# Row maxima of attention scores from 64 rows of TensorE instead of 128, the two halves of the keys on the two halves of the array

## The chip, the core and the metric

The kernel runs on one core of a Trainium2 chip. The metric is device time in microseconds (us) for one execution of the program; the smaller, the better. Times are medians of several runs.

## What is computed

One transformer layer: x is normalised over its 128 features, and the result is x + attention(xn) + mixture of experts(xn). There are 4 batches of 1024 tokens; attention has 8 heads. The part that this change touches is the softmax of the attention scores:

```python
q = jnp.concatenate([q_c, q_r], axis=-1)
k = jnp.concatenate([k_c, k_r], axis=-1)
scale = 1.0 / math.sqrt(D_K + D_HR)
scores = jnp.einsum('bhsd,bhtd->bhst', q, k) * scale
attn = jax.nn.softmax(scores, axis=-1)
o = jnp.einsum('bhst,bhtd->bhsd', attn, v_c)
```

Softmax subtracts a value near the largest score of each query row, so the kernel first computes scores once only to take their row maxima, and later computes them again, with the other index on the partitions, for the exponentials.

## The kernel before

Queries and keys are brought to a common space of KD = 64 features (32 latent ones and 32 rotary ones). Each is held as a sum of two rounded parts, high and low, for matmuls on the type float32r. `k_lh` holds on its partitions 0 to 63 the low part of the keys and on 64 to 127 the high part; `k_h1` holds on 0 to 63 the high part once more, and ones on the partitions above. `q_hh` holds the high part of the queries twice, on partitions 0 to 63 and on 64 to 127; `q_l1` holds the low part and three rows of corrections (67 rows in all, QS).

**Units and blocks.** A unit u is one pair of heads by one tile of 128 keys by 512 queries; 16 units make a block (4 heads, 512 queries, all 1024 keys), and 16 blocks make the 256 units. Between blocks 7 and 8 the mixture of experts runs (39 tiles of 256 slots). The order of the work on every engine is written out by hand, slot by slot.

**A slot on TensorE** (`slot(u)` of the tensor program) issues:
- `scores(u, 0)` and `scores(u, 1)`, L1168 and L1169: two matmuls each, accumulated in one bank, for each of two heads; ScalarE takes the exponential of the 128x1024 result into `probs` (L649), with a ring of 8.
- `maxima(u + LEAD)`, L1212: a tile of 128 queries against 1024 keys, as two matmuls (c = 0 and 1) of 512 keys each, into the two banks of `mx`. VectorE reduces each of the two to one column of maxima (L989) and gives back each half with `max_done`. LEAD is 22 units, so the first 22 (those with m < LEAD) run ahead of unit 0; there VectorE reduces both halves in one instruction (L985). The last 22 slots have none.
- every fourth slot (u % 4 == 1), `add_contexts`, L1193: for two tiles of keys, four heads at a time on four groups of 32 columns of the array, in float32.
- in some slots one small piece of work in the bank `aux`: a query (L1090), biases (L1097), the transposed maxima (L1101), the output (L1135), and once a block (u % 16 == 3, with use "sums") the sums of the exponentials, L1128, again on four groups of 32 columns.

In slots with u % 4 == 1 the maxima stand behind the contexts and ahead of the scores; with u % 4 == 2 between the scores of the two heads; with u % 4 == 3 and 0 behind the scores.

**GpSimd** adds the exponentials of most units into `psum` (L483), 5 pairs of units a block in the first half and 6 in the second, so that TensorE has less to sum. `add_sums` on TensorE waits for the last of them (`pool_added`), and the first of the next block waits for `sums_ready`. In the first half GpSimd also sends the rows of tokens to the experts' slots (L499), 64 indirect transfers in all; in the second it fetches the experts' results (L522).

Two lines in `slot(u)` show the places of the maxima around the scores:

```python
if u + LEAD < UNITS and u % 4 == 2:
    maxima(u + LEAD)
...
if u + LEAD < UNITS and (u % 4 in (0, 3) or u == EXPERTS_AT + 1):
    maxima(u + LEAD)
```

Of the kernel before, what the change touches and what calls it, by code (L numbers as in the profile page):

```python
# [12 lines left out]
P = 128  # L13
# [3 lines left out]
QC = 512  # L17
# [5 lines left out]
KD = DC + DR  # L23
# [44 lines left out]
def block_of(b):  # L68

    return b // (NC * H // GROUP), b % NC, b // NC % (H // GROUP)  # L70


def ring(b, h):
    return (b * GROUP + h) % RING
# [26 lines left out]
def early_max(m):  # L101

    return NQ <= m < LEAD and m % 2 == 1
# [27 lines left out]
def moe_transformer_layer(nc, x, up, weights, wo, consts, w1, w2, out):  # L131
    with ExitStack() as ctx:
        def sb(name, shape, dt=FP32):
            return ctx.enter_context(nc.sbuf_tensor(name, shape, dt))
# [9 lines left out]
        k_lh = sb("k_lh", [P, B * S], FP32R)  # L144
        k_h1 = sb("k_h1", [P, B * S], FP32R)
# [12 lines left out]
        q_hh = sb("q_hh", [P, RING, QC], FP32R)  # L158
# [877 lines left out]
        def _(pe):  # L1036
            pe.wait_ge(up_loaded, 16)
            for i, dst in enumerate((mx[:, 0:H * UP], mx[:, QC:QC + H * UP], cx[:, 0:H * UP])):
                for h in range(H):
                    at = (i * H + h) * DK  # L1040
                    last = pe.transpose(dst[:, h * UP:(h + 1) * UP], up_w[:, at:at + DK], up_w[:, 3 * H * DK:])
# [35 lines left out]
            for h in range(H):  # L1077
                last = pe.matmul(aux[:, h * UP:(h + 1) * UP], uq3[:, h * P:(h + 1) * P],
                                 ukT[:, h * UP:(h + 1) * UP], start=True, stop=True)
# [118 lines left out]
            def maxima(m):  # L1198

                b, h, t = m // BLOCK, m % BLOCK // 4, m % 4  # L1200
                pe.wait_ge(q_high, b * GROUP + h + 1)
                if m == NQ + 1:
                    pe.wait_ge(k_low, NQ)
                    pe.wait_ge(cq_low, NQ)
                earlier = [n for n in range(m) if early_max(n) == early_max(m)]
                place = sc[1] if early_max(m) else mx
                at, q, tile = block_of(b)[0] * S, ring(b, h), slice(t * P, (t + 1) * P)
                for c in range(NC):
                    if earlier and (c == 0 or m >= LEAD):
                        n = earlier[-1]  # L1210
                        pe.wait_ge(max_done, NC * n + (c + 1 if n >= LEAD else NC))
                    last = pe.matmul(place[:, c * QC:(c + 1) * QC], q_hh[:, q, tile],  # L1212
                                     k_lh[:, at + c * QC:at + (c + 1) * QC], start=True, stop=True)
                    if m >= LEAD:
                        last.then_inc(max_ready, 1)
                if m < LEAD:
                    last.then_inc(max_ready, NC)

            def slot(u):

                if u % 4 == 1 and u > 4 and u != EXPERTS_AT + 1:
                    add_contexts(u - 2)
                if u + LEAD < UNITS and u % 4 == 1 and u != EXPERTS_AT + 1:
                    maxima(u + LEAD)
                if u >= 0 and u != EXPERTS_AT:
                    scores(u, 0)
                if u + LEAD < UNITS and u % 4 == 2:
                    maxima(u + LEAD)
                if u >= 0 and u != EXPERTS_AT:
                    scores(u, 1)  # L1230
                if u + LEAD < UNITS and (u % 4 in (0, 3) or u == EXPERTS_AT + 1):
                    maxima(u + LEAD)
                if u == EXPERTS_AT + 1:
                    pe.wait_ge(y_copied, NTILES)
                if aux_in_slot(u):
                    fill(aux_in_slot(u))
                if u < 0:
                    beside(u + LEAD)
# [62 lines left out]
            for h in range(H):  # L1301
                rows = slice(h % GROUP * DC, (h % GROUP + 1) * DC)
                at = h // GROUP * D
                pe.matmul(mx[rows, at:at + D], v2[:, h * DC:(h + 1) * DC], wo_sb[:, h, :], start=True, stop=True)
            for h in range(H):
                last = pe.matmul(mx[:, 512:512 + D], vb[:, h * P:(h + 1) * P], wo_sb[:, h, :],
                                 start=(h == 0), stop=(h == H - 1))
# [15 lines left out]
            for half in range(2):  # L1323
                pe.wait_ge(last_scaled, half + 1)
                place = aux if half == 0 else mx[:, QC:2 * QC]
                for t in range(2):
                    last = pe.matmul(place[:, t * D:(t + 1) * D], ctxn[:, (half * 2 + t) * P:(half * 2 + t + 1) * P],
                                     wvo[:, block_of(NBLOCKS - 1)[2], :], start=True, stop=True)
# [73 lines left out]
```

## Time and profile before

| what | value |
|---|---|
| median of 3 runs | 809.29 us (808.57 to 810.36) |
| the profiled execution | 810.42 us, of which the span of the core is 808.6 us |
| TensorE busy | 773.7 us (96% of the span) |
| GpSimd busy | 587.5 us (73%) |
| VectorE busy | 550.7 us (68%) |
| ScalarE busy | 407.3 us (50%) |
| mean granted TensorE clock | 0.978 of full speed |

A busy share is a mean over very unlike stages: preparation (to about 80 us), the first eight blocks of attention (to about 383 us), the experts (to about 530 us), and the last eight blocks. The start of a matmul in the trace is a record; its end is modelled, so that a row of the trace gives 0.39 us for a matmul whose successor starts 0.23 us after it. What a matmul costs is therefore read from the distances between starts. PE is TensorE's matmuls, PEld its weight loads, DVE VectorE, ACT ScalarE, POOL GpSimd. A row of busy time by stretch gives the stretch, its length, busy us (with the count of instructions) of PE, PEld, DVE, ACT and POOL, then the granted TensorE clock, the busy share of the DMA engines and GB/s; `x2` at the end of a row of a timeline says that two like instructions are merged in it, and brackets hold the idle time of the engine ahead of the row.

### The profile page before, as it was taken

The page shows a single profiled execution, that of the slowest core. Times are in us where ns is not written, and L with a number is a line of the kernel's source. Part 1 is how long each engine was busy: PE and PEld are TensorE (multiplying, and loading weights), DVE is VectorE, ACT ScalarE, POOL GpSimd, SP SyncE. Part 2 cuts the span into 40 slices and gives each one's busy share as a digit, 9 for nine tenths or more (in the row PEclk, how much of TensorE's full clock was granted, in tenths as well). Part 3 has the DMA queues.
Part 4 walks back from the last instruction along what each step waited for, and adds up shares of the span by engine and source line. Part 5 has one row for each costly group of instructions (what it writes and reads, how often), then busy time and mean ns, then how long its engine had stood idle before and what let it go on. Part 6 is the DMA issues. An engine that isn't in the chain of part 4 may idle for free.

```text
span 808.6 us, 12729 instructions
## 1 busy us (share of the span) xinstructions
PE 773.7 (96%) x4284; PEld 512.1 (63%) x4284; DVE 550.7 (68%) x1121; ACT 407.3 (50%) x606; POOL 587.5 (73%) x362
## 2 busy tenths in 40 slices
PE   6887998999999999999999999999999999999997
PEld 5553554656555565655899999966656665655643
DVE  5888884767666576756688888777666676766303
ACT  3461444655555555555444444465655555554552
POOL 2470247999999999997345455579879898887991
PEclk9896799999999999999999999999999999999999
DMA  9930000111111111113678777622302121000121
GB/s 252 194 106 2 0 2 18 48 41 41 42 43 53 40 45 41 48 35 108 174 214 222 217 218 221 189 44 40 56 14 40 30 41 28 15 6 11 41 57 36
DMA packets 62968, 62.12 MB, mean 77 GB/s; under 512 B 10551, under 2 KB 47287, under 8 KB 62871
## 3 DMA queue, kind: packets, MB, share of 16 engines
q1 hardware_dynamic: 48504, 43.54, 21.3%
q0 software_dynamic: 5696, 13.58, 6.7%
q10 hardware_dynamic: 8704, 4.20, 1.8%
q8 instruction: 35, 0.57, 0.3%
q14 instruction: 29, 0.24, 0.1%
HBM read 41.89 MB, written 18.88 MB: 75 GB/s over the span
## 4 chain that ended last, share of the span: by engine, by line
PE 81%; issue 7%; DVE 5%; DMA 3%; ACT 2%; POOL 2%; SPq 1%; DVEq 0%; POOLq 0%; ACTq 0%
PE ps L1212 15%; PE ps L1168 14%; PE ps L1169 13%; PE ps L1193 13%; PE ps L1265 6%; PE ps L1255 5%; PE ps L1128 5%; PE ps L1090 2%; DMA w_t<-w 2%; POOL psum L483 2%; PE ps L1135 2%; DVE mcol L985 2%; ACT probs L649 1%; PE ps L1058 1%; PE ps L1061 1%
## 5 line engine op out<-in xcount | busy, mean ns | idle before, releaser
L989 DVE TENSOR_REDUCE mcol<-ps 128x1 f32<-128x512 f32 x468 | 301.5, 686 | 162.9 <-PE ps L1212 162.3
L649 ACT ACTIVATE probs<-ps 128x1024 f32<-128x1024 f32 x256 | 258.8, 1027 | 234.6 <-PE ps L1169 214.7
L483 POOL TENSOR_TENSOR psum<-psum,probs 128x1024 f32<-128x1024 f32 x134 | 318.7, 2436 | 16.7 <-DVE slot_of L830 15.9
L1168 PE MATMUL ps<-q_hh,k_lh 128*128 128x512 f32 x512 | 209.2, 409 | 1.1 <-ACT probs L649 1.0
L1169 PE MATMUL ps<-q_l,k_h 67*128 67x512 f32 x512 | 204.1, 399 | 0.0
L1212 PE MATMUL ps<-k_lh,q_hh 128*128 128x512 f32 x512 | 177.5, 427 | 13.1 <-DVE mcol L985 6.7
L1212 PEld LDWEIGHTS ps<-k_lh,q_hh 128*128 128x128 f32 x512 | 94.0, 196 | 92.4 <-issue 67.6
L508 POOL DMA_INDIRECT y_of_tokens<-y_out,dst_of x78 | 74.9, 961 | 77.0 <-DVE y_out L927 65.1
L483 POOL TENSOR_TENSOR psum<-probs 128x1024 f32<-128x1024 f32 x32 | 78.0, 2450 | 67.0 <-ACT probs L649 34.3
L1168 PEld LDWEIGHTS ps<-q_hh,k_lh 128*128 128x128 f32 x512 | 97.8, 191 | 44.0 <-issue 14.9
L1193 PE MATMUL ps<-probs,ckv 128*32 128x512 f32 x1024 | 123.1, 598 | 1.2 <-ACT probs L649 1.2
L1169 PEld LDWEIGHTS ps<-q_l,k_h 67*128 67x128 f32 x512 | 97.8, 191 | 19.3
L602 ACT ACTIVATE h_t<-ps,w_t 128x256 f32<-128x256 f32 x156 | 61.2, 475 | 79.7 <-PE ps L1255 79.7
L1265 PE MATMUL ps<-h_t,w_t 128*128 128x256 f32 x312 | 73.8, 379 | 0.0
L499 POOL DMA_INDIRECT x_sorted<-stage,slot_of x64 | 63.0, 984 | 12.8 <-issue 7.2
L1255 PE MATMUL ps<-xgT,w_hl 128*128 128x256 f32 x468 | 68.1, 295 | 0.5
L1193 PEld LDWEIGHTS ps<-probs,ckv 128*32 128x32 f32 x1024 | 26.9, 109 | 59.8 <-issue 56.6
L1255 PEld LDWEIGHTS ps<-xgT,w_hl 128*128 128x128 f32 x468 | 60.3, 190 | 5.6 <-issue 3.8
L1265 PEld LDWEIGHTS ps<-h_t,w_t 128*128 128x128 f32 x312 | 56.2, 190 | 6.0
L607 ACT ACTIVATE q_hh<-ps 128x512 fp32r<-128x512 f32 x64 | 38.0, 594 | 13.2 <-PE ps L1090 13.1
L942 DVE TENSOR_TENSOR q_l<-ps,q_hh 64x512 fp32r<-64x512 f32 x64 | 43.0, 672 | 0.0
L462 POOL TENSOR_SCALAR xn<-acc,mv,rstd 128x128 f32<-128x128 f32 x20 | 15.7, 797 | 29.2 <-DVE rstd L720 29.2
(144 smaller groups left out, 603.0 us busy)
## 6 DMA issues: line engine op xcount, KB each, us to landing
w_t<-w SPq DMA_DIRECT2D x39, 258.5 KB, 2.8
w_t<-w SPq DMA_DIRECT2D x39, 256.0 KB, 3.1
x_sorted<-zero_row SPq DMA_DIRECT2D x1, 5070.0 KB, 32.4
xg<-x_sorted SPq DMA_DIRECT2D x39, 130.0 KB
stage<-x_normalised ACTq DMA_DIRECT2D x32, 128.0 KB, 2.2
acc<-y_of_tokens POOLq DMA_DIRECT2D x8, 512.0 KB, 5.9
packed_w<-reciprocals SPq DMA_DIRECT2D x15, 256.0 KB
acc<-x SPq DMA_DIRECT2D x4, 512.0 KB, 7.1
```

The source lines that it names most:

```text
L483: pool.tensor_tensor(psum[:, pair, :], before, probs[:, u % PROBS, :], ALU.add).then_inc(pool_added, 1)
L499: pool.indirect_dma_start(out=xs_dram, out_offset=bass.IndirectOffsetOnAxis(ap=slot_of[:, k, t:t + 1], axis=0), in_=stage[:, t % STAGED, k ...
L508: pool.indirect_dma_start(out=y_dram, out_offset=bass.IndirectOffsetOnAxis(ap=dst_of[:, i % 4, a:a + 1], axis=0), in_=y_out[:, i % 4, a, : ...
L602: act.activation(h_t[:, i % 2, f * SLOTS:(f + 1) * SLOTS], ps[:, f * 512:f * 512 + SLOTS], ACT.Gelu, bias=w2_t[:, i % 3, FT * D + f:FT * D ...
L649: act.activation(probs[:, u % PROBS, :], sc[u % 2], ACT.Exp, scale=SCALE).then_inc(probs_ready, 1)
L989: dve.reduce_max(into[:, c:c + 1], mx[:, c * QC:(c + 1) * QC], AX.X).then_inc(max_done, 1)
L1168: pe.matmul(sc[u % 2][:, here], k_lh[:, at:at + P], q_hh[:, q, :], start=True, stop=False)
L1169: last = pe.matmul(sc[u % 2][:, here], k_h1[0:QS, at:at + P], q_l1[0:QS, q, :], start=False, stop=True)
L1193: last = pe.matmul(cx[h * DC:(h + 1) * DC, :], ckv[:, block_of(b)[0] * KT + kt, :], probs[:, unit % PROBS, h % 2 * QC:(h % 2 + 1) * QC], s ...
L1212: last = pe.matmul(place[:, c * QC:(c + 1) * QC], q_hh[:, q, tile], k_lh[:, at + c * QC:at + (c + 1) * QC], start=True, stop=True)
L1255: last = pe.matmul(ps[:, f * 512:f * 512 + SLOTS], w1_hl[:, i % 2, w, f * P:(f + 1) * P], xgT[:, i % 2, v, :], start=(w == v), stop=(w == 1))
L1265: last = pe.matmul(mx[:, 512:512 + SLOTS], w2_t[:, i % 3, f * P:(f + 1) * P], h_t[:, i % 2, f * SLOTS:(f + 1) * SLOTS], start=(f == 0), st ...
```

## The change

Before, each of the two matmuls of a maxima step contracts over all 128 rows: the high part of the queries, twice, against low and high parts of the keys. Now each contracts over 64 rows, with high parts of both alone. For the first 512 keys it takes the upper copies (rows 0 to 63: `q_hh` and `k_h1`), for the other 512 the lower copies (rows 64 to 127: `q_hh` and `k_lh`). The low part of the keys no longer enters into the maxima. The number of instructions, their semaphores and the banks that they write stay as they are.

```diff
@@ -1209,8 +1209,10 @@
                     if earlier and (c == 0 or m >= LEAD):
                         n = earlier[-1]
                         pe.wait_ge(max_done, NC * n + (c + 1 if n >= LEAD else NC))
-                    last = pe.matmul(place[:, c * QC:(c + 1) * QC], q_hh[:, q, tile],
-                                     k_lh[:, at + c * QC:at + (c + 1) * QC], start=True, stop=True)
+                    keys = slice(at + c * QC, at + (c + 1) * QC)
+                    rows, high = [(slice(0, KD), k_h1), (slice(KD, P), k_lh)][c]
+                    last = pe.matmul(place[:, c * QC:(c + 1) * QC], q_hh[rows, q, tile], high[rows, keys],
+                                     start=True, stop=True)
                     if m >= LEAD:
                         last.then_inc(max_ready, 1)
                 if m < LEAD:
```

Nothing is moved on any engine; two places on TensorE show what kind of neighbours the maxima have. In these rows an 8x512 or a 32x512 output is one whose matmul has as few columns of weights, and the names in brackets are the semaphores waited for. The first place is the end of a slot with u % 4 == 0 and the start of the next. Before:

```order
L1169 MATMUL ps<-q_l1,k_h1 128x512
L1212 MATMUL ps<-k_lh,q_hh 128x512 [waits max_done,q_high]
L1212 MATMUL ps<-k_lh,q_hh 128x512 [waits max_done]
L1193 MATMUL ps<-probs,ckv 32x512 [waits context_copied,probs_ready]
L1193 MATMUL ps<-probs,ckv 32x512 x7
L1212 MATMUL ps<-k_lh,q_hh 128x512 [waits max_done,q_high]
L1212 MATMUL ps<-k_lh,q_hh 128x512 [waits max_done]
L1168 MATMUL ps<-q_hh,k_lh 128x512 [waits probs_ready]
```

With the change:

```order
L1169 MATMUL ps<-q_l1,k_h1 128x512
L1214 MATMUL ps<-k_h1,q_hh 128x512 [waits max_done,q_high]
L1214 MATMUL ps<-k_lh,q_hh 128x512 [waits max_done]
L1193 MATMUL ps<-probs,ckv 32x512 [waits context_copied,probs_ready]
L1193 MATMUL ps<-probs,ckv 32x512 x7
L1214 MATMUL ps<-k_h1,q_hh 128x512 [waits max_done,q_high]
L1214 MATMUL ps<-k_lh,q_hh 128x512 [waits max_done]
L1168 MATMUL ps<-q_hh,k_lh 128x512 [waits probs_ready]
```

Each pair now takes its first matmul from `k_h1` on the upper rows, its second from `k_lh` on the lower ones; both pairs still have contexts on one side and scores on the other. The second place is a slot with u % 4 == 2, with the change:

```order
L1168 MATMUL ps<-q_hh,k_lh 128x512 [waits probs_ready]
L1169 MATMUL ps<-q_l1,k_h1 128x512
L1214 MATMUL ps<-k_h1,q_hh 128x512 [waits max_done,q_high]
L1214 MATMUL ps<-k_lh,q_hh 128x512 [waits max_done]
L1168 MATMUL ps<-q_hh,k_lh 128x512 [waits probs_ready]
L1169 MATMUL ps<-q_l1,k_h1 128x512
```

Here the pair stands between scores on both sides, and so between matmuls of more than 64 rows.

In the compiled program each matmul names the groups of rows and of columns of the array that it works on. Scores, queries, biases, the transposed maxima and the experts name all rows and all columns. Contexts and sums name all rows and one of four groups of columns. The maxima named all before; with the change the first of a pair names the upper half of the rows, the second the lower half.

## Rows read from the trace of the kernel before

**Rows 1.** The page: busy time of the engines, and the chain that ended last
```profile
PE 773.7 (96%) x4284; PEld 512.1 (63%) x4284; DVE 550.7 (68%) x1121; ACT 407.3 (50%) x606; POOL 587.5 (73%) x362
...
PE 81%; issue 7%; DVE 5%; DMA 3%; ACT 2%; POOL 2%; SPq 1%; DVEq 0%; POOLq 0%; ACTq 0%
```
**Rows 2.** Busy time by stretch: two blocks of the first half, one of the second
```profile
167.88:203.76 35.88, 35.88 (x202) 21.85 (x206) 24.06 (x41) 19.95 (x29) 33.94 (x21) 1.00 0.14 43
...
312.37:349.60 37.23, 35.96 (x199) 21.99 (x199) 25.12 (x42) 20.07 (x28) 34.98 (x21) 1.00 0.15 44
...
637.67:672.66 34.99, 34.99 (x194) 21.59 (x198) 24.07 (x41) 19.50 (x24) 31.10 (x15) 1.00 0.23 39
```
**Rows 3.** Waits of GpSimd (who waited for whom: us, times, longest) from 131.35 to 382.8
```profile
POOL x_sorted L499 <- issue: 7.2, 30, 0.3
POOL x_sorted L499 <- POOL psum L483: 5.6, 34, 0.2
POOL psum L483 <- PE ps L1128: 4.7, 1, 4.7
```
**Rows 4.** Timeline of TensorE's matmuls (start us, us, what) from 637.2, contexts and sums
```profile
637.04 0.63 PE L1212 MATMUL ps<-k_lh,q_hh 128*128 128x512 f32 x2
637.60 1.07 PE L1128 MATMUL ps<-psum,packed_c 128*32 128x512 f32 x8
...
639.45 0.50 PE L1168 MATMUL ps<-q_hh,k_lh 128*128 128x512 f32 x1
639.79 0.40 PE L1169 MATMUL ps<-q_l,k_h 67*128 67x512 f32 x1
...
640.48 0.63 PE L1212 MATMUL ps<-k_lh,q_hh 128*128 128x512 f32 x2
641.04 1.92 PE L1193 MATMUL ps<-probs,ckv 128*32 128x512 f32 x16
642.90 0.73 PE L1212 MATMUL ps<-k_lh,q_hh 128*128 128x512 f32 x2
643.46 0.40 PE L1168 MATMUL ps<-q_hh,k_lh 128*128 128x512 f32 x1
643.70 0.40 PE L1169 MATMUL ps<-q_l,k_h 67*128 67x512 f32 x1
```
**Rows 5.** Timeline of TensorE's weight loads in the same place
```profile
641.04 0.16 PEld L1193 LDWEIGHTS ps<-probs,ckv 128*32 128x32 f32 x8 [0.37 <-issue]
641.50 0.13 PEld L1193 LDWEIGHTS ps<-probs,ckv 128*32 128x32 f32 x4 [0.30 <-issue]
641.93 0.13 PEld L1193 LDWEIGHTS ps<-probs,ckv 128*32 128x32 f32 x4 [0.30 <-issue]
642.90 0.30 PEld L1212 LDWEIGHTS ps<-k_lh,q_hh 128*128 128x128 f32 x2 [0.84 <-issue]
...
643.47 0.19 PEld L1169 LDWEIGHTS ps<-q_l,k_h 67*128 67x128 f32 x1
```
**Rows 6.** Timeline of TensorE: a pair of maxima between scores, and a pair 1.64 us after another
```profile
645.09 0.64 PE L1212 MATMUL ps<-k_lh,q_hh 128*128 128x512 f32 x2
...
645.57 0.39 PE L1168 MATMUL ps<-q_hh,k_lh 128*128 128x512 f32 x1
...
646.96 0.63 PE L1212 MATMUL ps<-k_lh,q_hh 128*128 128x512 f32 x2
...
647.40 1.29 DVE L989 TENSOR_REDUCE mcol<-ps 128x1 f32<-128x512 f32 x2 [0.58 <-PE ps L1212]
...
648.60 0.64 PE L1212 MATMUL ps<-k_lh,q_hh 128*128 128x512 f32 x2
```
**Rows 7.** Timeline of GpSimd in a block of the second half
```profile
656.94 11.83 POOL L483 TENSOR_TENSOR psum<-psum,probs 128x1024 f32<-128x1024 f32 x5
```
**Rows 8.** The chain that ended last, pieces of it ahead of unit 0
```profile
64.69 1.20 PE ps L1212 x2
65.98 1.24 DVE mcol L985
```

## The prediction

> **What bounds the kernel now.** I read the page first, for shares: TensorE is busy for 96% of the span, and 81% of the chain that ended last is TensorE's [rows 1]. A mean over stages decides nothing, so I then read busy time block by block. In the second half of attention a block takes 34.99 us with TensorE busy for all of it and GpSimd for 31.10 [rows 2]; there TensorE is the bound, alone. In the first half it is a tie. TensorE needs 35.88 us for a block (its busy time where it filled the block, the first row), while GpSimd, from 131.35 to 382.8 us, waited for another engine only once, 4.7 us; all its other idle time is the 0.2 to 0.3 us ahead of each indirect transfer [rows 3]. The blocks that start at 167.88 and end at 349.60 are five, 36.34 us each, so GpSimd sets their length and TensorE has some 0.46 us to spare in each; the block that ends at 349.60 shows it, 37.23 us with TensorE busy for 35.96 [rows 2]. So a faster TensorE gains nothing in the first half, and a slower one costs there what goes beyond 0.46 us a block.
>
> **The unit price of a maxima matmul.** Two of them between scores take from 645.09 to 645.57, 0.48 us [rows 6]; with score starts 0.235 us apart (643.46 to 643.70 [rows 4]) I count 0.47 us a pair, 0.235 each. If the two halves of the rows work at the same time, a pair costs 0.235 us less. A block has 16 pairs: a gain of 3.76 us a block, at most. I take it that they do work at the same time, from the nearest row: four heads on four groups of columns start all 8 weight loads of two rounds within one row of 0.16 us, where one such load alone lasts about 0.11 [rows 5], and the 16 matmul records of contexts take 1.86 us [rows 4], four rounds and not sixteen.
>
> **The price of changing how the array is divided.** This is the term that decides. The program already leaves the undivided array for groups of columns, at contexts and sums, and returns. A pair of maxima ahead of contexts takes 640.48 to 641.04, 0.56 instead of 0.47: 0.09 more. The 16 context records take 1.86 us; rounds lie 0.43 us apart (641.50 to 641.93 [rows 5]), 1.72 for four: 0.14 more. The pair behind them takes 642.90 to 643.46: 0.09 more. Together 0.32 us for leaving and returning [rows 4]. At the sums it is 0.09 (637.04 to 637.60), 0.13 (1.85 against 1.72) and 0.10 (639.45 to 639.79 against 0.235), again 0.32 [rows 4]. Why: with no change of division the next weights are loaded while a matmul runs (the load for the score that starts at 643.70 starts at 643.47 [rows 5]); at a change the loader stands idle (0.37 us and 0.84 us ahead of the loads at 641.04 and 642.90) until the array is empty, and the load itself is then in the open [rows 5]. A load of 128 columns lasts 0.19 us, one of 32 some 0.11: a change into 128 columns costs 0.08 more than one into 32. Each of the 0.32 us has one of each kind, and both changes around a pair of half-row maxima load 128 columns: 0.40 for the two, **0.20 us a change**. The nearest bounds: nothing (nothing drains, loads stay hidden), and 0.20 plus one more open load of 0.11 us for each pair (two loads of a row start 0.11 apart: 0.30 less 0.19 [rows 5]), if the second half of the rows can't be loaded beside the first.
>
> The Trainium skill's page "TensorEngine Tiling (Array Packing)", section Key Properties, has the rule behind these rows, and it speaks against this change: "Changing tiling mode (not just tile) drains the TensorE". By the rule halves of rows are a mode of their own, and entering and leaving them drains as the columns do here.
>
> **How many changes.** Before, a block has 5 excursions, 4 contexts and 1 sums: 10 changes. Now: a pair ahead of contexts adds one (scores to rows; rows to columns stands for the old one), one behind them adds one, that is 8 for the four contexts. The four pairs between scores in slots u % 4 == 2 add two each, 8. Of the four in slots u % 4 == 3, three add two each, and the one ahead of the sums adds one: 7. 33 changes instead of 10, **23 more a block**.
>
> **Sum for a block.** 23 x 0.20 = 4.6 us lost, 16 x 0.235 = 3.76 us won: 0.84 us slower.
>
> **A second, smaller term: VectorE's return of the banks.** It reduces a pair in 1.29 us, starting 0.44 us after the pair (646.96, 647.40), and some 0.07 us of semaphores later, 1.80 us after the pair, the second bank is free [rows 6]. Where the next pair comes 1.64 us later (646.96 to 648.60 [rows 6]), its second matmul now starts 1.87 us after: no wait. With the change both start together: 0.21 to stream the first pair, 0.2 to return, 5 starts of 0.235, 0.1 to drain again bring the second load to about 1.67 us, and it waits 0.13 us. Three such places a block (slots 7, 11 and 15 of 16, each with one query between the pairs): 0.4 us. Elsewhere pairs lie further apart. Nothing is queued behind it but the next scores, which ScalarE, idle for almost half of a block (19.50 of 34.99 us busy [rows 2]), does not miss. **Together 1.24 us a block.**
>
> **Over the program.** Second half: units 128 to 233 have maxima, 6.6 blocks x 1.24 = 8.2 us, TensorE the bound throughout. First half: block 0 in full, 1.2 us, the other seven 1.24 - 0.46 = 0.78 us each, 5.5 us. Ahead of unit 0 there are 22 pairs at a low clock, where TensorE and VectorE wait for each other in turn: 1.20 us of maxima, 1.24 us of reduction [rows 8]. There the array is mostly idle when a pair comes, so that a change costs little, and two at once save one matmul, at half the clock twice 0.235 us, where the pair is on the chain, four or five times; with some of it taken by changes beside latents and queries I take 1.5 us won. The experts have no maxima: 0. The sum is 8.2 + 1.2 + 5.5 - 1.5 = 13.4 us. The profiled execution took 810.4 us; it would take 823.8. It lies 1.1 us above the median of the runs, 809.3, so the forecast for a median is **822.7 us**. With a price of a change between 0.17 and 0.23 us, 23 changes make a block 0.7 us cheaper or dearer, about 10 us over 14.6 blocks with the slack in between: 815 to 832 us for this case.
>
> **Rivals.**
> - *Rows are divided at no price.* Then a block of the second half loses 3.76 us. GpSimd allows it: its last additions end at 668.77 (656.94 and 11.83 [rows 7]) and the sums start at 672.66, the end of the block [rows 2], 3.9 us later. 6.6 x 3.76 = 24.8 us, block 0 gives 3.8, the other seven nothing since GpSimd sets them, the start 2: 30.6 us less, **779 us**. For it speaks that both halves together are the whole array, and that nothing in the trace shows halves of rows between undivided matmuls. Against it: every change of division in the trace is paid for. The Trainium skill's page "TensorE: Matmul & The Clock Gate", Part 3, would give this time: it has weight loads for other groups of rows running beside matmuls in flight, and a pack of tiles taking one matmul's time and some 4 ns a tile.
> - *Only the load is in the open, nothing drains.* 23 x 0.11 = 2.5 us lost, 3.76 won: 1.2 us less a block: 8.1 + 1.2 + 1.5 = 10.8 us less, **798 us**. The sign turns where a change costs 3.76 / 23 = 0.163 us; only 0.04 us lies between this and my 0.20.
> - *Halves loaded one after the other.* 16 x 0.11 = 1.8 us more a block, 3.0 in all: 6.6 x 3.0 + 3.0 + 7 x 2.54 - 1 = 39.6 us, **849 us**. The parallel loads on column groups [rows 5] speak against it, though each of those has a quarter of the columns.
> - *Changes are paid and halves do not work together.* 3.76 us more than my sum, 5.0 a block: 33 + 5 + 7 x 4.54 = 70 us, **879 us**.
> - *The change does not divide the rows.* 64 rows at full array take as long as 128 (67 rows take 0.235 us here as 128 do [rows 4]), so **809 us**. The compiled program names halves of the rows, which speaks against it.
>
> **How the numbers follow.** My case 0.55, loads in turn 0.10, no overlap 0.04, no price 0.12, load alone 0.12, no division 0.07. A measurement of this kernel tells some 0.2% (1.6 us) from no change. Slower by more: 0.55 + 0.10 + 0.04 less 0.02 for the edge of my case, 0.67. Within: 0.07 and 0.01 of that edge, 0.08. Faster: 0.24 and 0.01, 0.25. The range reaches down past the 798 us of the open load to 790, and up to 850 to take in loads in turn; it leaves out 779 and 879, 0.16 in all.
>
> **What would show it.** Right: in the timeline of the new kernel, pairs of maxima with starts about 0.02 us apart, no weight load beside the matmul ahead of them, 0.1 us between the end of streaming and that load; a pair between scores taking about 0.63 us to the next score instead of 0.48; blocks of the second half of about 36.2 us instead of 34.99; GpSimd waiting somewhat in the first half. Wrong: a pair of 0.24 us with the load in the row ahead (no price), starts 0.11 or 0.23 us apart (loads in turn, no overlap), or blocks of the second half shorter than 34.99 us.

## The result and the profile after

| | before | after |
|---|---|---|
| median | 809.46 us (808.57 to 810.36, 4 runs) | 823.31 us (823.09 to 824.20, 4 runs) |
| ratio, 95% interval | | 1.017 [1.0148, 1.0192] |
| profiled execution | 810.42 us, span 808.6 | 824.20 us, span 822.4 |

The kernel became 13.9 us slower; the forecast was 13.4 us. The page of the kernel after, its busy time, the chain that ended last, and the group of the first loads of the pairs:

```profile
PE 789.0 (96%) x4284; PEld 462.9 (56%) x4284; DVE 551.2 (67%) x1121; ACT 406.8 (49%) x606; POOL 586.6 (71%) x362
...
PE 87%; DVE 5%; DMA 3%; issue 2%; ACT 2%; SPq 1%; DVEq 0%
...
L1214 PEld LDWEIGHTS ps<-k_h,q_hh 64*128 64x128 f32 x256 | 48.5, 190 | 133.9 <-issue 118.5
```

TensorE's share is the same 96% as in [rows 1], and its share of the chain rose from 81% to 87%. The last row holds the news: the weight loader stood idle for 133.9 us ahead of the first load of the pairs, 118.5 of it with no engine to wait for. The same row before, for both loads of every pair, has 92.4 and 67.6:

```profile
L1212 PEld LDWEIGHTS ps<-k_lh,q_hh 128*128 128x128 f32 x512 | 94.0, 196 | 92.4 <-issue 67.6
```

The timeline of TensorE's matmuls after, start and length in us, shows the three kinds of neighbours that a pair has:

```profile
651.08 0.40 PE L1169 MATMUL ps<-q_l,k_h 67*128 67x512 f32 x1
651.41 0.50 PE L1214 MATMUL ps<-k_h,q_hh 64*128 64x512 f32 x1
651.41 0.49 PE L1214 MATMUL ps<-k_lh,q_hh 64*128 64x512 f32 x1
651.84 1.92 PE L1193 MATMUL ps<-probs,ckv 128*32 128x512 f32 x16
653.69 0.50 PE L1214 MATMUL ps<-k_h,q_hh 64*128 64x512 f32 x1
...
654.12 0.50 PE L1168 MATMUL ps<-q_hh,k_lh 128*128 128x512 f32 x1
654.46 0.39 PE L1169 MATMUL ps<-q_l,k_h 67*128 67x512 f32 x1
...
655.63 0.39 PE L1169 MATMUL ps<-q_l,k_h 67*128 67x512 f32 x1
655.95 0.50 PE L1214 MATMUL ps<-k_h,q_hh 64*128 64x512 f32 x1
655.95 0.49 PE L1214 MATMUL ps<-k_lh,q_hh 64*128 64x512 f32 x1
656.38 0.50 PE L1168 MATMUL ps<-q_hh,k_lh 128*128 128x512 f32 x1
656.72 0.40 PE L1169 MATMUL ps<-q_l,k_h 67*128 67x512 f32 x1
...
659.79 0.49 PE L1214 MATMUL ps<-k_h,q_hh 64*128 64x512 f32 x1
659.86 0.50 PE L1214 MATMUL ps<-k_lh,q_hh 64*128 64x512 f32 x1
```

Three starts before, to compare with:

```profile
640.25 0.39 PE L1169 MATMUL ps<-q_l,k_h 67*128 67x512 f32 x1
...
644.87 0.39 PE L1169 MATMUL ps<-q_l,k_h 67*128 67x512 f32 x1
...
645.80 0.40 PE L1169 MATMUL ps<-q_l,k_h 67*128 67x512 f32 x1
```

- *Between scores.* From the score ahead of the pair to the second score behind it, 655.63 to 656.72, is 1.09 us. Undivided it was 0.93, 644.87 to 645.80: **0.16 us more**, where 2 x 0.20 - 0.235 = 0.165 was forecast.
- *Ahead of contexts.* Score to contexts, 651.08 to 651.84, is 0.76; before it is 0.79 (640.25 to 641.04 [rows 4]). 0.03 less.
- *Behind contexts.* Contexts to the second score behind the pair, 651.84 to 654.46, is 2.62 against 2.66 (641.04 to 643.70 [rows 4]). 0.04 less.

The weight loads of the same stretch, with the loader's idle time ahead of them in brackets:

```profile
655.40 0.19 PEld L1169 LDWEIGHTS ps<-q_l,k_h 67*128 67x128 f32 x1
655.95 0.18 PEld L1214 LDWEIGHTS ps<-k_h,q_hh 64*128 64x128 f32 x1 [0.36 <-issue]
655.95 0.18 PEld L1214 LDWEIGHTS ps<-k_lh,q_hh 64*128 64x128 f32 x1
656.38 0.19 PEld L1168 LDWEIGHTS ps<-q_hh,k_lh 128*128 128x128 f32 x1 [0.24 <-issue]
```

The load of the score at 655.63 starts 0.23 us ahead of its matmul, hidden. That of the pair starts no sooner than the pair, and so does that of the score behind it. Both halves load within the same 0.01 us. The Trainium skill's page "TensorEngine Tiling (Array Packing)", Key Properties, says that a change of mode drains TensorE; these rows agree, at 0.16 us net for two changes and an overlapped pair.

**Where the 13.8 us of span came from.** The starts of the sums (L1128), read from the chain, cut the program into blocks. After:

```profile
134.81 4.39 PE ps L1128 x24
...
172.31 2.71 PE ps L1128 x24
...
356.11 2.71 PE ps L1128 x24
...
387.04 2.58 PE ps L1128 x24
...
576.71 1.85 PE ps L1128 x16
...
756.14 1.85 PE ps L1128 x16
```

The same starts before (167.88 and 349.60 stand in [rows 2]):

```profile
131.35 4.39 PE ps L1128 x24
...
379.82 2.58 PE ps L1128 x24
...
567.68 1.85 PE ps L1128 x16
...
742.67 1.90 PE ps L1128 x16
```

| stretch | before | after | more | forecast |
|---|---|---|---|---|
| start to the first sums | 131.35 | 134.81 | 3.46 | 1.2 - 1.5 = -0.3 |
| seven blocks of the first half | 248.47 | 252.23 | 3.76 | 5.5 |
| experts and block 8 | 187.86 | 189.67 | 1.81 | 1.5 |
| five blocks of the second half | 174.99 | 179.43 | 4.44 (0.89 each) | 6.2 (1.24 each) |
| to the end | 65.93 | 66.26 | 0.33 | 0.5 |

The forecasts of the last three rows are the 8.2 us of the second half, split by its units (20, 80 and 6 of the 106 that have maxima); those of the first two are the forecast's block 0, its start and its seven blocks as they stand. The total agrees better than its terms: the blocks cost 3.4 us less than forecast (1.74 in the first half, 1.62 in the second), the start 3.8 us more. The start splits at the first score of unit 0, which comes at 80.15 before and at 80.62 after: 0.5 us later, where 1.5 us won was forecast, and 3.0 us more from there to the first sums, where 1.2 was. Busy time by stretch, after, a block of the first half and one of the second (columns as in [rows 2]):

```profile
172.31:209.04 36.73, 36.73 (x203) 18.50 (x206) 24.11 (x40) 19.94 (x29) 34.77 (x22) 1.00 0.15 42
612.62:648.49 35.87, 35.87 (x195) 18.23 (x198) 24.11 (x40) 19.52 (x24) 31.01 (x15) 1.00 0.18 32
```

TensorE now fills the blocks of the first half too. 36.73 us is its need of before, 35.88 [rows 2], and 0.85 to 0.88; GpSimd has the time to spare. The five blocks from 172.31 to 356.11 are 36.76 us each against 36.34, 0.42 more: 0.88 less the 0.46 us that TensorE had to spare.

### The profile page after: what moved, and what is told of

Same layout as the page of the kernel before. It is cut to its first block, busy times and chain, and to the rows that moved or that the text cites. A ratio compares the mean times of both kernels' runs of the same rounds, so it can differ in the third digit from the quotient of the medians.

```text
span 822.4 us, 12729 instructions
## 1 busy us (share of the span) xinstructions
PE 789.0 (96%) x4284; PEld 462.9 (56%) x4284; DVE 551.2 (67%) x1121; ACT 406.8 (49%) x606; POOL 586.6 (71%) x362
## 4 chain that ended last, share of the span: by engine, by line
PE 87%; DVE 5%; DMA 3%; issue 2%; ACT 2%; SPq 1%; DVEq 0%
PE ps L1168 18%; PE ps L1169 14%; PE ps L1193 14%; PE ps L1214 13%; PE ps L1267 6%; PE ps L1128 5%; PE ps L1257 5%; PE ps L1090 3%; PE ps L1135 2%; DMA w_t<-w 2%; DVE mcol L985 1%; ACT probs L649 1%; PE ps L1058 1%; DMA xg<-x_sorted 1%; PE ps L1061 1%
## 5 line engine op out<-in xcount | busy, mean ns | idle before, releaser
L1168 PE MATMUL ps<-q_hh,k_lh 128*128 128x512 f32 x512 | 222.9, 435 | 0.9 <-ACT probs L649 0.8
L1214 PE MATMUL ps<-k_h,q_hh 64*128 64x512 f32 x256 | 130.8, 512 | 13.3 <-DVE mcol L985 7.7
L1214 PE MATMUL ps<-k_lh,q_hh 64*128 64x512 f32 x256 | 131.8, 516 | 0.1
L1214 PEld LDWEIGHTS ps<-k_h,q_hh 64*128 64x128 f32 x256 | 48.5, 190 | 133.9 <-issue 118.5
L1214 PEld LDWEIGHTS ps<-k_lh,q_hh 64*128 64x128 f32 x256 | 48.4, 189 | 2.0 <-DVE mcol L989 1.7
```

What stands on the lines that cost most here:

```text
L1168: pe.matmul(sc[u % 2][:, here], k_lh[:, at:at + P], q_hh[:, q, :], start=True, stop=False)
L1214: last = pe.matmul(place[:, c * QC:(c + 1) * QC], q_hh[rows, q, tile], high[rows, keys], start=True, stop=True)
```

## The experiments

Every edit stands in `maxima()` of the changed kernel, unless said otherwise; a block is one of the second half. Every ratio is to the kernel before, run beside the experiments, with its 95% interval; its median there was 809.43 us for experiments 1 to 4, 810.45 for 5 to 8 and 808.54 for 9 to 11, so that runs of different groups are compared by their ratios.

**1. Both matmuls of a pair on the same half of the rows.** The same changes of division, without work at once. The second matmul contracts the high keys from `k_h1`.

```diff
-                    rows, high = [(slice(0, KD), k_h1), (slice(KD, P), k_lh)][c]
+                    rows, high = slice(0, KD), k_h1
```

> Both matmuls of every pair of maxima take the upper 64 rows of the array (and the high keys that lie there); the number of changes of division stays as in the changed kernel, the pair can no longer work at the same time. The maxima are the same values. Theory 1 (a pair works at once, and what is lost is lost at the changes of division): one more 0.235 us for each of the 16 pairs of a block, 3.76 us, so a block of the second half goes from 35.88 to 39.6 us, and the time from 823 to some 823 + 6.6 x 3.76 + 8 x 3.7 = 878 us; the starts of a pair lie 0.21 to 0.33 us apart in the timeline. Rival (the halves of a pair slow each other, so that working at once gives little): under 850 us.

871.9 us, 1.0766 [1.0740, 1.0792]. A block:

```profile
607.97:647.28 39.31, 39.31 (x195) 19.73 (x198) 24.11 (x41) 19.99 (x24) 30.22 (x14) 1.00 0.11 22
```

39.31 us is 3.43 more than the 35.88 with both halves, 0.214 us a pair; 0.235 was the price of a whole matmul. The halves do work at once, and this is what it is worth. The distance to 0.235 is largely a wait for VectorE that only closer pairs meet (experiment 8, 0.2 us a block).

**2. The same with 65 rows instead of 64.** The 65th row of `k_h1` holds ones, so that one more product enters into each maximum.

```diff
+                    rows, high = slice(0, KD + 1), k_h1
```

> Both matmuls of a pair contract over rows 0 to 64, 65 rows instead of 64, so the matmul takes the whole array, as the scores with 67 rows do. It leaves the maxima wrong by one product: row 64 adds the query's first high part times one. Theory 1: no change of division beyond the 10 of the kernel before, no pair at once: the time of the kernel before, 809 us within 1 us, and blocks of the second half of 35.0 us. Rival (high keys alone or fewer rows cost or save something by themselves): another time than 809, between 805 and 823.

810.2 us, 1.0034 [1.0010, 1.0059], blocks of 35.04 us, against 34.99 to 35.00 before. That is 0.3% more than before and beyond the interval; four of its ten runs took 814 to 816.5 us, the others 808 to 810.5, and what sets the four apart is not shown. A pair between scores:

```profile
644.38 0.62 PE L1214 MATMUL ps<-k_h,q_hh 65*128 65x512 f32 x2
644.84 0.40 PE L1168 MATMUL ps<-q_hh,k_lh 128*128 128x512 f32 x1
```

The pair takes 0.46 us to the next score, as undivided. One row more or less decides whether the array is divided. What is lost in experiment 1 is the division, not the fewer rows or the other tile of keys.

**3 and 4. Pairs beside contexts alone, and pairs by scores alone.** In 3 only the pairs of slots with u % 4 == 0 and 1 are divided, in 4 only the others.

```diff
-                    rows, high = [(slice(0, KD), k_h1), (slice(KD, P), k_lh)][c]
+                    rows, high = slice(0, P), k_lh
+                    if m >= LEAD and (m - LEAD) % 4 in (0, 1):    # experiment 4: in (2, 3)
+                        rows, high = [(slice(0, KD), k_h1), (slice(KD, P), k_lh)][c]
```

> Halves of rows only for the pairs that have contexts on one side (slots with u % 4 of 0 and 1); the other pairs, and all ahead of unit 0, contract over all 128 rows as before. Theory 1: such a pair adds one change of division instead of two, and it saves 0.235 us. In the profile of the changed kernel the stretch from the last score to contexts is 0.76 us against 0.79 before, and contexts to the second score 2.62 against 2.66. So 0.03 to 0.04 us won a pair, 0.3 us a block: 34.7 us for a block of the second half, nothing in the first half where GpSimd sets the pace, 807.5 us in all. Rival (division of rows costs by the pair, not by its neighbours): half of what the change lost, 816 us.

> The complement of the run before: halves of rows only for the pairs in slots with u % 4 of 2 and 3, between scores but for one a block; the others, and all ahead of unit 0, as before. Theory 1: 7 pairs a block at 0.15 us each (1.09 us from score to score with the change against 0.94), 1.05 less 0.03 for the pair ahead of the sums: blocks of the second half of 36.0 us, of the first half of 36.9 us instead of 36.34; 809.3 + 6.6 x 1.05 + 8 x 0.55 + 0.3 = 821 us. Rival (by the pair, not by its neighbours): 816 us.

Experiment 3: 807.43 us, 0.9970 [0.9956, 0.9985], the first version here that beats both kernels. Experiment 4: 824.96 us, 1.0183 [1.0158, 1.0208], by its blocks slower than with all pairs divided. A block of experiment 3:

```profile
635.66:670.40 34.74, 34.74 (x194) 20.13 (x198) 24.05 (x41) 19.49 (x24) 31.07 (x15) 1.00 0.22 39
```

Its blocks are on average 34.77 us, 0.23 shorter than before: eight pairs at -0.03 and -0.04 make -0.28. Blocks of experiment 4 are 36.05 us, 1.05 longer. Seven pairs that stand between scores at 0.16 would be 1.12; place by place in one block, six cost 0.14 to 0.18, the seventh 0.02 (it stands ahead of a query that waited for VectorE already before, as the section on the forecast shows), the pair ahead of the sums -0.04, and three undivided pairs take 0.02 to 0.04 longer to their contexts. The two results add up to 0.82 of the 0.88 us. So the sign depends on the place: by contexts a pair shares a change of division that is paid anyway.

**5 and 6. Which pairs make the start slow.** 5 divides only the pairs from m = LEAD on (issued beside scores), 6 only the 22 ahead of unit 0.

```diff
-                    rows, high = [(slice(0, KD), k_h1), (slice(KD, P), k_lh)][c]
+                    rows, high = slice(0, P), k_lh
+                    if m >= LEAD:                                 # experiment 6: m < LEAD
+                        rows, high = [(slice(0, KD), k_h1), (slice(KD, P), k_lh)][c]
```

> Halves of rows for all pairs from unit 0 on, the 22 pairs ahead of it contract over all 128 rows as before. In the changed kernel the first sums come at 134.81 us instead of 131.35, because TensorE's clock stays at the lower level until about 97 us instead of 91. Theory 1a (the pairs ahead of unit 0 are not the cause, since the run with halves only between scores has it too): the first sums at 134 to 135 us and 823 us in all; blocks as with the change. Rival 1b (the divided pairs ahead of unit 0 leave TensorE more idle and so keep its clock down): the first sums at 132.3 us, 820.5 us in all.

> Halves of rows only for the 22 pairs ahead of unit 0, everything after as before. Theory 1a: first sums within 1 us of 131.35, 809 us in all, block lengths as before. Rival 1b: first sums at 134.4 us, 812.5 us in all.

Experiment 5: 823.84 us, 1.0184 [1.0153, 1.0215]. Experiment 6: 809.39 us, 1.0001 [0.9981, 1.0022]. By the medians the early pairs neither cost nor gain anything that shows, and the later ones carry the whole loss. The single profiled execution of 5 was 821.37 us and would have left it open; its first sums started at 132.67, between before and after, where the theory had 134 to 135. Single executions also differ in the clock: this one has a granted clock of 0.57 from 111 to 119 us, after has 1.00 there, and both before and after fall to the lower level for 3.4 us at the first sums (from 131.2 and from 134.7), which 5 and 6 do not. A start read from one execution is uncertain by a microsecond or two.

**7. How much of a change is the weight load.** The pairs from LEAD on have 32 queries instead of 128, so their loads are short; maxima of three quarters of the queries are left out, and the exponential is taken of a thousandth of the score.

```diff
-                    last = pe.matmul(place[:, c * QC:(c + 1) * QC], q_hh[rows, q, tile], high[rows, keys],
+                    wide = P if m < LEAD else 32
+                    last = pe.matmul(place[0:wide, c * QC:(c + 1) * QC], q_hh[rows, q, tile][:, 0:wide], high[rows, keys],
```

> The changed kernel with 32 queries instead of 128 in each pair of maxima from unit 0 on: the weight load has 32 columns, the streamed keys, the halves of the rows and the number of changes of division stay. It leaves out three quarters of the maxima (96 of 128 rows of each keep old values), and the exponentials get a thousandth of their scale, so that they stay finite. Theory 1 (at a change of division the array is emptied and then the load lies in the open): entering a pair costs 0.08 us less (0.19 against 0.11 us a load), 16 x 0.08 = 1.3 us a block: blocks of the second half of 34.6 us instead of 35.88, GpSimd again sets the first half at 36.3, about 811 us in all. Rival (the load is hidden, the whole price is the emptying of the array): 823 us, blocks of 35.9 us.

810.08 us, 0.9996 [0.9973, 1.0018]; a block:

```profile
606.29:640.97 34.68, 34.62 (x191) 16.91 (x191) 24.10 (x40) 19.51 (x24) 31.04 (x15) 1.00 0.16 28
```

That is 1.20 us less than with 128 queries, 0.075 us a pair, about the 0.08 by which a load of 128 columns lasts longer than one of 32: 0.18 in the rows above for 655.95, and here

```profile
603.90 0.10 PEld L1215 LDWEIGHTS ps<-k_h,q_hh 64*32 64x32 f32 x1 [0.36 <-issue]
```

The load lies in the open at each pair, as forecast. That 32 columns also empty sooner than 128 is a rival that this run does not separate; for the load speaks that its 0.08 accounts for the whole difference.

**8. VectorE's return of the banks.** VectorE reduces half of the columns of each bank, leaving out the other half; the exponential as in 7.

```diff
-                            dve.reduce_max(into[:, c:c + 1], mx[:, c * QC:(c + 1) * QC], AX.X).then_inc(max_done, 1)
+                            dve.reduce_max(into[:, c:c + 1], mx[:, c * QC:c * QC + QC // 2], AX.X).then_inc(max_done, 1)
```

> The changed kernel with each of VectorE's reductions of maxima over 256 of the 512 columns, from unit 0 on. It leaves out half of the keys from the maxima, and the exponentials get a thousandth of their scale, so that they stay finite. Theory 1 (the loss lies at changes of division, VectorE gives the banks back in time in nearly all places): 823 us less at most 1.5, blocks of the second half of 35.8 us. Rival (the pair now starts both its matmuls at once and waits for VectorE to give back the second bank, as the second term of the prediction had it): 0.4 us a block less and more where the waits add up, under 818 us.

814.87 us, 1.0068 [1.0044, 1.0091]. More came off than the 1.5 us that my theory allowed, and by the total it looks like the rival. The blocks say otherwise: 35.67 us, only 0.22 less, where the rival had 0.4 or more. Of the 8.2 us of span, 4.5 were gained ahead of the first sums (130.30 against 134.81), 1.4 in the six blocks behind, and about 0.2 a block later. Of the 4.5, 1.9 lie ahead of the first score of unit 0 (78.74 against 80.62), where this edit changes nothing, so that they are a difference between single executions; 0.2 lie between that score and the first contexts, and 2.4 between these and the first sums. There VectorE also does the routing of tokens; that TensorE's waits for it are what the 2.4 us are is likely and not shown. The wait itself shows in the timeline after: the second matmul of the pair at 659.79 starts 0.07 us behind the first, and two like it in the block from 648.49 start 0.09 and 0.07 behind. VectorE began to reduce the pair ahead, whose loads started at 657.99, here:

```profile
658.52 1.29 DVE L989 TENSOR_REDUCE mcol<-ps 128x1 f32<-128x512 f32 x2 [0.74 <-PE ps L1214]
```

It ends at 659.81, and the second matmul follows at 659.86. Three places make 0.23 us, and 0.22 is what went away.

**9 and 10. The sums beside contexts.** Experiment 3 with the sums moved by one slot, so that sums and contexts share one excursion (9), and the kernel before with the sums moved alone (10).

```diff
-    use = {1: ("query", b + 1, 3), 3: ("sums", b - 1, 0), 5: ("bias", b + 1, 0), 7: ("query", b + 2, 0),
+    use = {1: ("query", b + 1, 3), 4: ("sums", b - 1, 0), 5: ("bias", b + 1, 0), 7: ("query", b + 2, 0),
...
-    if u == EXPERTS_AT + 3:
+    if u == EXPERTS_AT + 4:
```

> Halves of rows only for the pairs beside contexts, as in the run of that kind (807.4 us, blocks of the second half of 34.77 us), and the sums of the exponentials one slot later, at the end of the slot with u % 16 == 4, where contexts follow at once. Both work on groups of columns, so that a block has one excursion from the undivided array less. Theory 1 (each excursion costs 0.32 us, wherever it is): blocks of the second half of 34.45 us, nothing in the first half, where GpSimd sets the pace; 805.3 us in all. Rival (the later sums hold up GpSimd or the exponentials): no gain, or blocks longer than 34.77 us.

> The kernel before, with all maxima over 128 rows, and the sums moved beside the contexts as in the run beside this one. Theory 1: one excursion of 0.32 us less a block: blocks of the second half of 34.68 us instead of 35.0, and 0.997 of the time before, 807.3 us. Rival (later sums hold up others): no gain.

Experiment 9: 806.85 us, 0.9977 [0.9965, 0.9989], blocks of 34.73, where 34.45 was expected: no gain over experiment 3 that shows. Experiment 10: 807.98 us, 0.9990 [0.9977, 1.0003], which the total does not tell from before, and blocks of 34.93: 0.07 us less than before, where 0.32 was expected. The excursion was saved; something took 0.25 us back. The timeline of 10 shows what, at the end of the same block (matmuls, the load of a score, ScalarE):

```profile
668.53 0.60 ACT L607 ACTIVATE q_hh<-ps 128x512 fp32r<-128x512 f32 x1
...
669.01 1.96 ACT L649 ACTIVATE probs<-ps 128x1024 f32<-128x1024 f32 x2
...
669.50 0.64 PE L1214 MATMUL ps<-k_lh,q_hh 128*128 128x512 f32 x2
...
670.11 0.19 PEld L1168 LDWEIGHTS ps<-q_hh,k_lh 128*128 128x128 f32 x1 [0.41 <-ACT probs L649]
670.11 0.50 PE L1168 MATMUL ps<-q_hh,k_lh 128*128 128x512 f32 x1
...
670.45 0.40 PE L1169 MATMUL ps<-q_l,k_h 67*128 67x512 f32 x1
```

With the sums gone from slot 3, the score behind this pair comes earlier and now waits for ScalarE to release its bank, behind the copy of a query. The pair takes 0.61 us to the score instead of 0.47, and the score's successor comes after 0.34 instead of 0.235 because its load was held up too: 0.14 + 0.105 = 0.245 us. So 0.32 - 0.25 = 0.07, which is what was measured. The same wait, 0.40 to 0.43 us of idle loader, stands at this place in experiment 9. The excursion's price holds; the bank that ScalarE gives back was the next limit.

**11. Are the pairs of the first units what makes the start slow.** All pairs are divided but those of units 0 to 7 (m from 22 to 29).

```diff
-                    rows, high = [(slice(0, KD), k_h1), (slice(KD, P), k_lh)][c]
+                    rows, high = slice(0, P), k_lh
+                    if not LEAD <= m < LEAD + 8:
+                        rows, high = [(slice(0, KD), k_h1), (slice(KD, P), k_lh)][c]
```

> The changed kernel, but the 8 pairs issued in units 0 to 7 contract over all 128 rows. TensorE's clock rose to its upper level between 94 and 101 us in the six kernels so far that divide pairs between scores, and between 88 and 91 us in the four that do not. Theory 1c (the divided pairs between scores in the first units put the rise off): the rise at 88 to 92 us, the first sums some 3 us earlier than with the change, at 131 to 132.5 us, and 820.5 us in all. Rival (the rise lies elsewhere, or what is lost up to the first sums are waits for VectorE in units 8 to 16): the first sums at 133.5 us or later, 823 us in all.

818.15 us (817.95 to 819.85), 1.0123 [1.0103, 1.0142], with blocks of 35.90. Eight undivided pairs give 5.2 us of the 13.9 back by the medians, and 3.8 by the ratios (1.0170 less 1.0123), which allow for the other median of before. The granted clock in the stretches in which it rises (the third number from the end); before:

```profile
90.00:91.00 1.00, 1.00 (x5) 0.81 (x4) 1.00 (x4) 0.41 (x1) 0.00 (x0) 0.87 0.00 0
```

After:

```profile
96.00:97.00 1.00, 1.00 (x3) 0.46 (x2) 0.00 (x0) 0.00 (x0) 1.00 (x1) 0.50 0.00 0
97.00:98.00 1.00, 1.00 (x7) 0.34 (x10) 0.26 (x1) 0.69 (x1) 0.10 (x1) 0.93 0.00 0
```

In experiment 11:

```profile
89.00:90.00 1.00, 1.00 (x5) 0.77 (x4) 1.00 (x3) 0.92 (x2) 0.00 (x0) 0.96 0.00 0
```

0.50 is the 1.2 GHz level and 1.00 the 2.4 GHz level. In before and experiments 2, 3, 6, 9, 10 and 11, whose pairs between scores in the first units are undivided, it rises between 88 and 91 us; in after and experiments 1, 4, 5, 7 and 8, where they are divided, between 94 and 102. From 86 us to the rise, TensorE is shown busy all the time in before and after; from 82 to 86 it was idle for 1.8 and 1.4 us. What goes with the later rise I read from the first score of unit 0 to the first contexts:

| kernel | first score | first contexts | distance | first sums |
|---|---|---|---|---|
| before | 80.15 | 94.73 | 14.6 | 131.35 |
| 3, by contexts | 79.34 | 93.72 | 14.4 | 130.49 |
| 6, early only | 79.31 | 93.42 | 14.1 | 130.13 |
| 11, from unit 8 | 78.76 | 92.88 | 14.1 | 129.48 |
| after | 80.62 | 97.64 | 17.0 | 134.81 |
| 4, by scores | 80.35 | 97.10 | 16.8 | 134.02 |
| 5, late only | 78.77 | 95.47 | 16.7 | 132.67 |
| 8, short reduction | 78.74 | 95.52 | 16.8 | 130.30 |

These are starts in one execution of each. The distance falls into two groups 2.1 to 2.9 us apart, and the groups are those of the clock; the other five fit in, with 14.4, 14.6 and 14.4 us for experiments 2, 9 and 10, 16.6 for 7, and 18.1 for 1, whose pairs do not work at once. How much of the distance is the clock's, and how much the price of the divided pairs themselves, shows at the same score, the last that 11 starts ahead of its rise:

```profile
89.05 0.42 PE L1169 MATMUL ps<-q_l,k_h 67*128 67x512 f32 x1
```

After, it is

```profile
91.36 0.63 PE L1169 MATMUL ps<-q_l,k_h 67*128 67x512 f32 x1
```

That is 10.3 us behind the first score in 11 and 10.7 in after. So 0.4 to 0.5 of the 2.9 us was lost while both were at the lower level, and 2.4 us in the stretch in which 11 has the upper one. Time at the upper level earlier on does not shorten the distance: 3 has 5.5 us of it at the lower level, before, 6 and 11 have 10.1 to 10.5, and all four take 14.1 to 14.6.

The first score lies anywhere from 78.7 to 80.6 in the table whether the early pairs are divided (after, 6, 11) or not (3, 4, 5). Experiment 8 keeps the long first distance and gains behind the contexts, 34.8 us to the sums instead of 37.2. The first sums of 11 came earlier than its theory had them (129.48 for 131 to 132.5), and 1.9 of the 5.3 us to after lie ahead of the first score, where the two kernels are the same.

## Why the forecast held, and which of its steps did not

- **Halves work at once: right.** Starts of the two matmuls 0.00 to 0.01 us apart, and 0.214 us a pair by experiment 1, for a forecast of 0.235.
- **Price of a change of division, 0.20 us: right.** A pair between scores gives (0.16 + 0.235) / 2 = 0.20. Over a block, 0.67 us are left without the wait for VectorE (experiment 8), and 23 p - 3.76 = 0.67 would give p = 0.193. What is missing is a wait of a query for VectorE that was there before and that a drain now covers, once a block: before, the query came 0.52 us behind its pair and the next score 0.34 behind the query, instead of 0.47 and 0.235 elsewhere, 0.16 us in all. With it p = (3.76 + 0.67 + 0.16) / 23 = 0.20. The forecast's sum for a block left this term out. One of its signs came otherwise than stated: 0.63 us from a pair to the next score, and it is 0.43 (655.95 to 656.38). The price lies not there but in the 0.09 us ahead of the pair (655.63 to 655.95 is 0.32 instead of 0.235) and the 0.105 behind the next score (656.38 to 656.72 is 0.34). The loader's idle time ahead of that query before,

```profile
664.26 0.19 PEld L1090 LDWEIGHTS ps<-xq,wq_abs 128*128 128x128 f32 x1 [0.32 <-DVE acc L965]
```

and after, about the 0.24 of any load behind a pair:

```profile
675.85 0.19 PEld L1090 LDWEIGHTS ps<-xq,wq_abs 128*128 128x128 f32 x1 [0.26 <-DVE acc L965]
```

- **How many changes, 23 more: right.** Experiments 3 and 4 split them by place, and each half came out as counted: -0.23 and +1.05 us.
- **VectorE's return of the banks, 0.4 us a block: the right places, mis-sized.** There are three, as forecast, but each is 0.07 to 0.09 us, not 0.13: 0.22 in all by experiment 8. The forecast had placed the second load 1.67 us behind the pair and the free bank 1.80 behind it; the load wanted to come about 1.80 us behind (657.99 to 659.79), and the bank came free after 1.87.
- **The first half: right in kind, high by the same two terms.** GpSimd set the block before and TensorE does now; 0.88 - 0.46 = 0.42 a block in the five blocks in the middle. The seven stretches took 3.76 us and not 5.5.
- **The start, 1.5 us won ahead of unit 0 and 1.2 lost in block 0: this step failed.** The 1.5 us do not show; experiment 6 has its interval from -1.5 to +1.8 us, so that a small gain is not excluded. In the profiles the first score is 0.5 us later and not 1.5 earlier, and block 0 costs 3.0 us and not 1.2 (first score to first sums, 51.2 before and 54.2 after); experiment 11 gives 3.8 us by the ratios for its first eight pairs. The forecast priced its pairs at the upper level of the clock and did not ask what a divided pair does to the time at which the clock rises. Of the 5.3 us between the first sums of 11 and of after, 2.9 are the longer distance from the first score to the contexts (17.0 against 14.1) in the two profiles, 2.4 of it with 11 at the upper level and after at the lower. The rest, 0.6 us between the contexts and the sums and 1.9 us in the start of the first score, is of the size by which single executions differ, and stays open.

So that the total was hit to 0.5 us is luck, two errors against each other: 3.4 us too much in the blocks (1.24 us forecast for one against 0.88), and 3.8 us too little at the start. The mechanism of the blocks is shown all the same, by its price and its places.

The rivals: with no price for a change, or the load alone, a block would have become shorter than 34.99 us, and it became 35.88. Loads in turn would have shown starts 0.11 us apart. No overlap is experiment 1, and no division experiment 2: their kernels came out at 871.9 and 810.2 us where the forecast had 879 and 809 for those cases.

**Two rules of the array's halves.** The Trainium skill's page "TensorE: Matmul & The Clock Gate", Part 3, has tiles starting some 4 ns apart, and loads pulled ahead of matmuls in flight when they go to row groups that these do not use. The first is seen here, as starts in the same 0.01 us. The second gives nothing where a half follows an undivided score, which uses all the rows: there the pair's load starts 0.32 us behind the score's start (655.63 to 655.95), 0.09 after the 0.235 that a score takes.

## What to carry to other kernels

- Before dividing an array in two for 64-row matmuls, count the changes of division and not the matmuls. A pair of 512 columns saved 0.21 to 0.235 us and cost 0.20 for each change: it loses 0.16 us among undivided neighbours and gains 0.03 to 0.04 beside work that is divided anyway (experiment 3, 0.3% faster than before). By the same sum, an estimate that no run here tests, two pairs in a row would gain 2 x 0.235 - 2 x 0.20 = 0.07 us.
- Where an engine is a little idle in a block, that slack hides a loss only up to its own size. And what is saved on the engine that sets the time (0.32 us of an excursion) can be lost again where the next engine comes due (0.25 us, ScalarE). Look up the release of the bank that the earlier instruction will want.
- A term that fits in total is not shown: cut the span at the same instructions in both kernels and compare each piece with its own term.

## What the runs showed of the hardware that was not expected

- The granted clock of TensorE rose at 88 to 91 us in kernels whose first units kept undivided pairs between scores, and at 94 to 102 us where those were divided, with TensorE shown busy from 86 us on in before and after. The first contexts came 2.1 to 2.9 us later behind the first score, 2.4 of 2.9 us in the stretch where the clocks differ. Why it rises later I did not isolate.
- 64 rows divide the array and 65 do not: 871.9 against 810.2 us for kernels that differ in this row alone.
- The loads of 128 columns for both halves start together, with no 0.11 us between them, and a pair's matmuls start 0.00 to 0.01 us apart.
